# Eigenvalues from two wide bisection passes and a cubic through pivot products

## What was changed

There are two refinement passes instead of four. Each has 11 points for each eigenvalue instead of 7, two of them below the interval and two at or above its end, so 22 columns run through the recurrence. Behind the second pass the pivots q, which the last pass left, are clipped and multiplied together in 16 groups of 16 rows; ratios of the products at neighbouring points give the characteristic polynomial at four points around the eigenvalue; a cubic goes through them and three Newton steps find its root. The weight preparation and everything after lam stay as they were.

```diff
-PASSES = 5
+EDGES = MSEC + 4
+PASSES = 3
+NEWTON = 3
+ROWS_PER_PRODUCT = 16
...
-        F_CUT = T2 * MSEC
+        F_CUT = T2 * EDGES
...
-                for t in range(T2):
-                    last = v.tensor_scalar(lam[:, t:t + 1], width[:, :], (MSEC + 1) / 2.0, lo[:, t:t + 1], ALU.mult, ALU.add)
+                ch.link(TS(q[:, :, 0:F_CUT], q[:, :, 0:F_CUT], PIVOT_LIMIT, -PIVOT_LIMIT, ALU.min, ALU.max))
+                rows = N
+                while rows > GROUPS:
+                    rows //= 2
+                    ch.link(TT(q[:, 0:rows, 0:F_CUT], q[:, 0:2 * rows:2, 0:F_CUT], q[:, 1:2 * rows:2, 0:F_CUT], ALU.mult))
+                ch.link(v.tensor_single_scalar(q[:, 0:GROUPS, 0:F_CUT], q[:, 0:GROUPS, 0:F_CUT], NO_ZERO, ALU.add))
+                p_at = q[:, 0:GROUPS, 0:F_CUT].rearrange("p g (t s) -> p g t s", t=T2)
+                for t in range(T2):
+                    last = ch.mark(v.reciprocal(inv_p[:, :, t, :], p_at[:, :, t, 0:EDGES - 1]))
+                ch.reach(last)
+                for t in range(T2):
+                    last = ch.mark(TT(ratio_p[:, :, t, :], inv_p[:, :, t, :], p_at[:, :, t, 1:EDGES], ALU.mult))
+                ch.reach(last)
+                ch.link(TS(ratio_p[:, :, :, :], ratio_p[:, :, :, :], RATIO_LIMIT, -RATIO_LIMIT, ALU.min, ALU.max))
+                groups = GROUPS
+                while groups > 1:
+                    groups //= 2
+                    ch.link(TT(ratio_p[:, 0:groups, :, :], ratio_p[:, 0:groups, :, :], ratio_p[:, groups:2 * groups, :, :], ALU.mult))
...
+                for n, values in enumerate((here[:, :, 0:S], here[:, :, 1:S + 1], here[:, :, 2:S + 2], x_at[:, :, 1:S + 1], x_at[:, :, 2:S + 2],
+                                            cnt_at[:, :, 1:S + 1])):
+                    last = ch.mark(TT(picked[:, n, :, :], values, own[:, :, :], ALU.mult))
+                ch.reach(last)
+                ch.link(v.tensor_reduce(ends[:, :, :], picked[:, :, :, :], AX.X, ALU.add))
...
+                ch.link(TT(c1[:, :], c1[:, :], c3[:, :], ALU.subtract))
...
+                for _ in range(NEWTON):
+                    r = root_s[:, :]
+                    v_val = ch.mark(TT(val[:, :], c3[:, :], r, ALU.mult))
+                    v_slope = ch.mark(TT(slope[:, :], c33[:, :], r, ALU.mult))
+                    ch.reach(v_val)
+                    v_val = ch.mark(TT(val[:, :], val[:, :], c2[:, :], ALU.add))
+                    ch.reach(v_slope)
+                    v_slope = ch.mark(TT(slope[:, :], slope[:, :], c22[:, :], ALU.add))
...
+                    ch.link(STT(val[:, :], val[:, :], 1.0, slope[:, :], ALU.add, ALU.mult))
+                    ch.link(TT(r, r, val[:, :], ALU.subtract))
+                    ch.link(TS(r, r, 0.0, 1.0, ALU.max, ALU.min))
+                ch.link(TT(gap[:, :], right, left, ALU.subtract))
+                ch.link(TT(gap[:, :], gap[:, :], root_s[:, :], ALU.mult))
+                last = TT(lam[:, :], gap[:, :], left, ALU.add)
```

More of the change, by code:

```diff
@@ L18 @@
 MSEC = 7
-PASSES = 5
+EDGES = MSEC + 4
+PASSES = 3
+NEWTON = 3
+ROWS_PER_PRODUCT = 16
+PIVOT_LIMIT, RATIO_LIMIT, NO_ZERO = 1e15, 1e6, 1e-37
 LEVELS = 8
@@ L25 @@
 CONSTS = [("ident", T2 * (N + PAD)), ("below", T2 * (N + PAD)), ("above", T2 * N), ("level", T2 * N),
-          ("causal", T2 * N), ("col_index", N), ("row_index", T2), ("sections", MSEC), ("grid", GRID_POINTS), ("ones", P)]
+          ("causal", T2 * N), ("col_index", N), ("row_index", T2), ("sections", EDGES), ("grid", GRID_POINTS), ("ones", P)]
 CONST_W = sum(w for _, w in CONSTS)
@@ L40, in constants @@
         "grid": np.arange(P)[:, None] * GRID_POINTS + np.arange(GRID_POINTS)[None] + 1,
-        "sections": np.broadcast_to(np.arange(1, MSEC + 1)[None], (P, MSEC)), "ones": np.ones((P, P)),
+        "sections": np.broadcast_to(np.arange(-1, EDGES - 1)[None], (P, EDGES)), "ones": np.ones((P, P)),
     }
@@ L556, in build @@
         F = GRID_POINTS
-        F_CUT = T2 * MSEC
+        F_CUT = T2 * EDGES
+        F_MAX = max(F, F_CUT)
         HALF = N // 2
@@ L561, in build @@
         AHEAD = 32
-        q = sb("q", [P, N, F])
+        q = sb("q", [P, N, F_MAX])
         lo = sb("lo", [P, T2])
         width = sb("width", [P, 1])
[L565 to L570, removed]
+        xs = sb("xs", [P, F_MAX])
+        nxs = sb("nxs", [P, F_MAX])
+        rec = sb("rec", [P, 2, F_MAX])
+        neg = sb("neg", [P, 2, CHUNK, F_MAX])
+        flags = sb("flags", [P, 2, CHUNK, F_MAX])
+        cnt = sb("cnt", [P, F_MAX])
         below_i = sb("below_i", [P, N])
@@ L574, in build @@
         lam = sb("lam", [P, T2])
+        GROUPS = N // ROWS_PER_PRODUCT
+        inv_p = sb("inv_p", [P, GROUPS, T2, EDGES - 1])
+        ratio_p = sb("ratio_p", [P, GROUPS, T2, EDGES - 1])
+        own = sb("own", [P, T2, MSEC + 1])
+        picked = sb("picked", [P, 6, T2, MSEC + 1])
+        ends = sb("ends", [P, 6, T2])
+        falls, root_s, gap, c1, c2, c3, c22, c33, val, slope = (sb(n, [P, T2]) for n in (
+            "falls", "root_s", "section_gap", "c1", "c2", "c3", "c22", "c33", "val", "slope"))
         GRID = P * F + 1
@@ L737, in _ @@
                     for t in range(T2):
-                        last = v.tensor_scalar(xs[:, t * MSEC:(t + 1) * MSEC], c["sections"], width[:, :], lo[:, t:t + 1], ALU.mult, ALU.add)
+                        last = v.tensor_scalar(xs[:, t * EDGES:(t + 1) * EDGES], c["sections"], width[:, :], lo[:, t:t + 1], ALU.mult, ALU.add)
                     ch.link(last)
@@ L741, in _ @@
                     for t in range(T2):
-                        last = v.tensor_scalar(hit[:, t, :], cnt[:, t * MSEC:(t + 1) * MSEC], c["row_index"][:, t:t + 1], None, ALU.is_le)
+                        last = v.tensor_scalar(hit[:, t, :], cnt[:, t * EDGES + 2:t * EDGES + 2 + MSEC], c["row_index"][:, t:t + 1], None, ALU.is_le)
                     ch.link(last)
@@ L746, in _ @@
                     ch.link(v.tensor_single_scalar(width[:, :], width[:, :], 1.0 / (MSEC + 1), ALU.mult))
-                for t in range(T2):
-                    last = v.tensor_scalar(lam[:, t:t + 1], width[:, :], (MSEC + 1) / 2.0, lo[:, t:t + 1], ALU.mult, ALU.add)
+                dve.sem_clear(b_s)
+                ch = Chain(dve, b_s)
+                TT, TS, STT = v.tensor_tensor, v.tensor_scalar, v.scalar_tensor_tensor
+                ch.link(TS(q[:, :, 0:F_CUT], q[:, :, 0:F_CUT], PIVOT_LIMIT, -PIVOT_LIMIT, ALU.min, ALU.max))
@@ new lines, in _ @@
+                for t in range(T2):
+                    last = ch.mark(TS(own[:, t, :], c["sections"][:, 1:MSEC + 2], nhit[:, t:t + 1], None, ALU.is_equal))
+                ch.reach(last)
+                x_at = xs[:, 0:F_CUT].rearrange("p (t s) -> p t s", t=T2)
+                cnt_at = cnt[:, 0:F_CUT].rearrange("p (t s) -> p t s", t=T2)
+                here, S = ratio_p[:, 0, :, :], MSEC + 1
+                for n, values in enumerate((here[:, :, 0:S], here[:, :, 1:S + 1], here[:, :, 2:S + 2], x_at[:, :, 1:S + 1], x_at[:, :, 2:S + 2],
+                                            cnt_at[:, :, 1:S + 1])):
+                    last = ch.mark(TT(picked[:, n, :, :], values, own[:, :, :], ALU.mult))
@@ new lines, in _ @@
+                ch.reach(last)
+                ch.link(v.tensor_reduce(ends[:, :, :], picked[:, :, :, :], AX.X, ALU.add))
+                before, p1, after, left, right, below_left = (ends[:, n, :] for n in range(6))
+                ch.link(v.reciprocal(before, before))
+                ch.link(TT(after, after, p1, ALU.mult))
+                ch.link(TT(c2[:, :], p1, before, ALU.add))
+                ch.link(TS(c2[:, :], c2[:, :], 0.5, -1.0, ALU.mult, ALU.add))
+                ch.link(STT(c3[:, :], p1, -3.0, after, ALU.mult, ALU.add))
@@ new lines, in _ @@
+                ch.link(TT(c3[:, :], c3[:, :], before, ALU.subtract))
+                ch.link(TS(c3[:, :], c3[:, :], 1.0 / 6.0, 0.5, ALU.mult, ALU.add))
+                ch.link(STT(c1[:, :], p1, -1.0, c2[:, :], ALU.add, ALU.subtract))
+                ch.link(TT(c1[:, :], c1[:, :], c3[:, :], ALU.subtract))
+                v.tensor_single_scalar(c22[:, :], c2[:, :], 2.0, ALU.mult)
+                v.tensor_single_scalar(c33[:, :], c3[:, :], 3.0, ALU.mult)
+                v.tensor_single_scalar(falls[:, :], p1, 0.0, ALU.is_lt)
@@ new lines, in _ @@
+                ch.link(TS(root_s[:, :], p1, 0.0, -1.0, ALU.min, ALU.mult))
+                ch.link(v.tensor_single_scalar(root_s[:, :], root_s[:, :], 1.0, ALU.add))
+                ch.link(v.reciprocal(root_s[:, :], root_s[:, :]))
+                ch.link(TT(val[:, :], c["row_index"], below_left, ALU.is_gt))
+                ch.link(TT(root_s[:, :], root_s[:, :], val[:, :], ALU.subtract))
+                ch.link(TT(root_s[:, :], root_s[:, :], falls[:, :], ALU.mult))
+                ch.link(TT(root_s[:, :], root_s[:, :], val[:, :], ALU.add))
@@ new lines, in _ @@
+                for _ in range(NEWTON):
[6 more added lines that the diff above has]
```

(17 more changed lines are left out.)

## What the kernel has to compute

```python
def _L1_gnn_ref(features, A, W1, b1, W2, b2):
    deg = jnp.sum(A, axis=0) + jnp.sum(A, axis=1) - jnp.diagonal(A)
    d_inv_sqrt = jnp.where(deg > 0, jax.lax.rsqrt(deg), 0.0)
    L = jnp.diag(deg) - A
    L_norm = d_inv_sqrt[:, None] * L * d_inv_sqrt[None, :]
    _, U = jnp.linalg.eigh(L_norm)
    agg = jnp.einsum('mn,bnd->bmd', U.T, features)
    h = jax.nn.relu(agg @ W1 + b1)
    out = h @ W2 + b2
    return jnp.einsum('nm,bmd->bnd', U, out)

x = _layernorm(x + _L0_gnn_ref(...))
x = _layernorm(x + _L1_gnn_ref(...))
x = _layernorm(x + _L2_gnn_ref(...))
x = _layernorm(x + _L3_gnn_ref(...))
```

## Where the time went without the edit

| | |
|---|---|
| median of 3 runs | 2623.09 us (2620.32 to 2623.52) |
| profiled execution, its time | 2623.09 us |
| profiled execution, its span | 2621.4 us |
| VectorE busy | 1913.7 us (73%) |
| TensorE busy | 1774.8 us (68%) |
| ScalarE busy | 852.8 us (33%) |
| GpSimd busy | 255.7 us (10%) |

### Profiler output for the unedited kernel

The page is one execution under the profiler, slowest core; times in us unless marked ns, Lnnn a source line. Parts: engine busy times, 40 slices in busy tenths (PEclk is TensorE's granted clock), DMA queues, the critical chain, the costliest instruction groups (busy, mean ns, idle before and its releaser), DMA issues. The chain is left out here.

```text
span 2621.4 us, 39790 instructions
## 1 busy us (share of the span) xinstructions
PE 1774.8 (68%) x10972; PEld 1519.4 (58%) x10972; DVE 1913.7 (73%) x10217; ACT 852.8 (33%) x2704; POOL 255.7 (10%) x367
## 2 busy tenths in 40 slices
PE   6888888999999300000005047689899898999987
PEld 6887888888888200000004036568777776877876
DVE  6888888888888899898899967744453635546354
ACT  2333333344444300000001025434444353444534
POOL 0000000000000242232222002200000101001010
PEclk9999999999999655555557568899999999999999
DMA  0000000000000100000000002100000000000000
GB/s 28 1 2 1 2 1 2 2 2 1 2 2 2 54 0 0 1 0 1 1 0 1 1 9 64 56 9 14 3 16 0 16 0 16 16 0 16 0 8 8
DMA packets 23017, 23.25 MB, mean 9 GB/s; under 512 B 1584, under 2 KB 19664, under 8 KB 22736
## 3 DMA queue, kind: packets, MB, share of 16 engines
q1 hardware_dynamic: 20304, 13.15, 1.7%
q0 software_dynamic: 2560, 8.39, 1.0%
HBM read 13.15 MB, written 8.39 MB: 8 GB/s over the span
## 5 line engine op out<-in xcount | busy, mean ns | idle before, releaser
L275 PE MATMUL bank<-const 128*128 128x128 f32 x2404 | 376.8, 285 | 2.5 <-PEq L149 2.5
L275 PEld LDWEIGHTS bank<-const 128*128 128x128 f32 x2404 | 311.9, 193 | 2.6 <-issue 2.5
L709 DVE SCALAR_TENSOR_TENSOR q<-rec,nb,q 128x14 f32<-128x14 f32 (+1 forms) x1270 | 276.8, 257 | 0.0
L1452 ACT ACTIVATE gate<-bank,gbias 128x128 f32<-128x128 f32 (+3 forms) x576 | 208.8, 433 | 180.7 <-PE bank L1407 134.0
L705 DVE RECIPROCAL rec<-q 128x14 f32<-128x14 f32 (+1 forms) x1270 | 247.8, 237 | 11.8 <-DVE q L709 1.4
L816 PE MATMUL bank<-tq,const 128*128 128x1 f32 x2 | 0.6, 362 | 367.0 <-DVEq L896 367.0
L816 PEld LDWEIGHTS bank<-tq,const 128*128 128x128 f32 x2 | 0.5, 313 | 367.1 <-DVEq L896 367.1
L304 PE MATMUL bank<-R,A 128*128 128x128 f32 x1278 | 186.4, 277 | 1.3 <-DVE A L486 0.4
L1393 PE MATMUL bank<-hcur,WihT 128*128 128x128 f32 (+2 forms) x768 | 182.1, 399 | 0.0
L304 PEld LDWEIGHTS bank<-R,A 128*128 128x128 f32 x1278 | 163.3, 192 | 3.9 <-DVE A L486 3.9
L1393 PEld LDWEIGHTS bank<-hcur,WihT 128*128 128x128 f32 x768 | 151.9, 200 | 18.8
(11 more groups left out here) (365 smaller groups left out, 4036.8 us busy)
## 6 DMA issues: line engine op xcount, KB each, us to landing
xnext<-in_x SPq DMA_DIRECT2D x16, 256.0 KB, 3.1
x_scratch<-x1out POOLq DMA_DIRECT2D x16, 256.0 KB, 3.6
xin<-x_scratch SPq DMA_DIRECT2D x16, 256.0 KB, 2.7
out<-yout POOLq DMA_DIRECT2D x16, 256.0 KB, 2.8
const<-in_consts SPq DMA_DIRECT2D x1, 1495.5 KB, 6.3
adjN<-in_adj SPq DMA_DIRECT2D x1, 256.0 KB, 6.5
wqkv<-in_L_gnn_Wqkv SPq DMA_DIRECT2D x1, 192.0 KB, 7.1
W<-in_L_gnn_W SPq DMA_DIRECT2D x2, 64.0 KB, 3.0
```

Source lines behind the costliest of these rows:

```text
L275: mm(banks[7][:, 0, 0:P], ones, ident1, start=True, stop=True)
L709: done[side] = ch.mark(v.scalar_tensor_tensor(q[:, r, 0:points], rec[:, side, 0:points], nb2[:, max(r, r + side):max(r, r + side) + 1], q[ ...
L1452: A_(gate[g][k][:, 0:width_], fl(banks[4 * g + k])[:, 0:width_], ACT.Tanh if k == G_ else ACT.Sigmoid, bias=gbias[:, (p - 1) * GATES + k:( ...
```

## Measured

Run time went down by 5.3%.

The changed kernel takes 2482.35 us (median of 4 runs, 2481.21 to 2483.36) beside 2622.4 us for the kernel before, measured alongside: a ratio of 0.9467, 95% interval 0.945 to 0.9483.

What follows compares the result with a forecast made beforehand. VectorE was taken to bound the bisection stage: passes fall from about 365 to about 210 us, giving back 155 us; less a tail of about 29 us, the net gain is about 126 us, hence 2497 us, range 2486 to 2509 us.

Steps and rivals of the forecast that it cites:

- That VectorE bounds the stage, and that lam's readers wait for it: Bisection stage: VectorE, running pivot recurrence steps, is the bound; the eigenvectors wait for lam, so all 155 us lie on the path.
- That four passes cover about 365 us and each is worth its period of 92.1 us: Refinement passes before the change: one takes 92.1 us, four with one loop turn fewer than passes about 365 us.
- That a pass of 22 columns costs 106.6 us: New refinement pass: 92.1 us plus 12.9 us for some 16 chunks and about 1.6 us for wider other operations.
- That the tail costs about 29 us: VectorE work behind the last pass: clip, products, small dependent operations and an allowance make about 29 us.
- The clip of 5632 numbers: In the tail on VectorE: costs up to 6 us, at near 1.06 ns a number.
- The operations on two columns: In the tail: some 60 dependent operations at about 0.22 us each, independent ones overlapping, make 11 to 12 us.
- The products: In the tail on VectorE: four halving products, 5280 numbers together, cost 5.6 to 6 us.
- the operations between: In the tail: reciprocals, ratios, clips and masked picks, put at 5 us as an allowance.
- The feared way to a slower kernel: Tail code behind the loop: some 50 of roughly 85 instructions each wait 3.1 us, adding 155 us: 2652 us; slower 0.02.

## Looking back

### Why the prediction was right about the direction and short of the size

**The main cause.** The kernel became faster because refinement passes on VectorE were the whole of the path through this stage and two of four are gone. Three versions give the ledger; lam holds the eigenvalues. With two of the old passes only and nothing added, the kernel took 2439.3 us, 185.4 us less than the kernel before beside it. Widening those two passes from 14 to 22 columns, still without the cubic, brought it to 2458.53 us, 19.2 us back. The tail of products, cubic and Newton steps then gives 2482.35 us, 23.8 us more; this last time is from another series, in which the kernel before was 2.3 us faster. The traces agree: from the start of the first pass to lam ready are 365.6 us before, 181.6 us with two narrow passes, 201.3 us with two wide ones and 225.4 us with the tail, that is -184.0, +19.7 and +24.1 us.

**That VectorE bounds the stage, and that lam's readers wait for it: right.** The first reader of lam moved from 1376.5 to 1235.9 us and everything behind it kept its length, 1244.9 and 1245.2 us. TensorE rests 140 us less, but that changes nothing: its granted clock is 0.50 of full speed, 1.2 GHz and the lower of its two levels, through the stage in both traces, and in the 199.1 us from lam's first reader on the mean is 0.66 before and 0.65 after.

**That four passes cover about 365 us and each is worth its period of 92.1 us: right.** Two fewer gave 184 us.

**That a pass of 22 columns costs 106.6 us: wrong, 102.1 us.** A step of the recurrence is two reciprocals and two multiply-adds, and GpSimd counts the signs in chunks of eight steps. The failed step of the forecast is the one that took a chunk at 22 columns as halfway between 14 and 30 columns, 6.08 us; it takes 5.78 us. The difference of 0.30 us over some 16 chunks is 4.8 us a pass, and the pass came out 4.5 us shorter than forecast; the two passes took 201 us in place of 210. The trace of the kernel before has both widths from which it was taken, 30 columns and then 14 (start us, duration us, instruction):

```profile
941.16 1.20 POOL L646 TENSOR_TENSOR neg<-neg,flags 128x480 f32<-128x480 f32 x1
941.42 1.14 DVE L709 SCALAR_TENSOR_TENSOR q<-rec,nb,q 128x30 f32<-128x30 f32 x2
942.48 0.53 DVE L705 RECIPROCAL rec<-q 128x30 f32<-128x30 f32 x2
...
945.42 0.53 DVE L705 RECIPROCAL rec<-q 128x30 f32<-128x30 f32 x2
...
1221.75 0.48 DVE L709 SCALAR_TENSOR_TENSOR q<-rec,nb,q 128x14 f32<-128x14 f32 x2
...
1222.42 0.79 DVE L709 SCALAR_TENSOR_TENSOR q<-rec,nb,q 128x14 f32<-128x14 f32 x2
1222.50 0.69 POOL L646 TENSOR_TENSOR neg<-neg,flags 128x224 f32<-128x224 f32 x1
1223.14 0.35 DVE L705 RECIPROCAL rec<-q 128x14 f32<-128x14 f32 x2
...
1225.95 0.36 DVE L705 RECIPROCAL rec<-q 128x14 f32<-128x14 f32 x2
```

Two things bend the line. The undisturbed step is 0.563 us at 14 columns (the median; here five steps from 1223.14 to 1225.95), 0.628 at 22 and 0.735 at 30 (four from 942.48 to 945.42); in a version with 38 columns it was 0.843 us. The middle of 0.563 and 0.735 is 0.649, which is 0.021 us too much, or 0.17 us over eight steps. The rest of a chunk is 0.77 us at 14 columns (5.27 less eight times 0.563), 0.76 at 22 and 1.01 at 30; the middle lies 0.13 us too high. Adding both gives the 0.30 us. This rest is the signal to GpSimd and the stalls of multiply-adds beside it. The pair that meets an addition takes 0.42 us more than an undisturbed one at 14 columns, 0.52 at 22 and 0.77 at 30; at 14 columns a second pair, beside a comparison, takes 0.48 us, which adds 0.11. What is left for the signal is 0.24 us at each width. With the additions on GpSimd taken out, a chunk of 22 columns took 5.27 us, that is eight plain steps and 0.25 us.

**That the tail costs about 29 us: wrong by 4.8 us, it takes 24.2 us.** Two terms were too large. The clip of 5632 numbers was priced at up to 6 us, like an operation with two tensor inputs, and took 3.09 us: 0.55 ns a number against the 1.06 ns of the comparison over 7680 that served as the price. The Trainium skill, "VectorE: DVE Perf Modes", section "Mode 2×_2P", states that an operation with one tensor input can use both read ports and pass two fp32 numbers a cycle, and that one with two tensor inputs cannot; the trace agrees, with 0.55 ns a number for the clip and 6.24 us for the 5280 products. The operations on two columns were put at 11 to 12 us and took 8.9 us (1226.52 to 1235.38): a dependent one follows the last after 0.195 us, not 0.22, and a Newton step of 13 runs in 1.65 us, since value and slope overlap. The products (6.24 us against 5.6 to 6) and the operations between (5.9 us against an allowance of 5) cost a little more than forecast.

**The feared way to a slower kernel, waits for code behind the loop: did not occur.** The loop's turn waits 3.28 us, once; of the 85 operations of the tail none shows an idle time over 0.31 us before it. With the tail taken out, the wait before lam's first reader was 0.53 us as with it.

So both misses have the same sign, about 9 us in the passes and 5 us in the tail, and together they are nearly all of the 14.65 us between 2497 and 2482.35 us. The range reached 11 us downward, enough for either miss and not for both.

### What to carry to other kernels

In this serial recurrence over short rows a step's time grew far less than its numbers: going from 14 to 22 columns, 57% more numbers, cost 11% more time a pass. In such a case look whether width and a closed form at the end can replace passes: here the wider passes and the tail together cost 44 us (19.7 and 24.1) against the 184 us of the two passes that went. When the cost at a new width is taken from two known ones, break the period up first, into the plain step, the signal and the collision with another engine, and ask of each how it grows; one straight line through the sum was 5% off, and straight lines through each part would add up to the same. Price a one-input sweep by a one-input row and a strided reduction by a strided one.

### What the runs showed of the hardware that was not expected

A VectorE multiply-add with two SBUF inputs that starts while GpSimd adds two tensors stands until that addition ends: the pair takes 0.88 us instead of 0.36 at 22 columns, 1.14 at 30 and 1.42 at 38, while the additions take 0.95, 1.20 and 1.46 us. With the additions taken out, the long pairs are gone. Beside GpSimd's comparisons with zero, which take as long (1.27 us for two at 22 columns), no pair stands until the comparison ends, but some are held, by 0.15 us at most: at 14 columns one pair in each chunk takes 0.48 us, at 22 columns 2 of the 56 pairs beside comparisons alone take 0.45 and 0.47 us, at 30 columns 4 of 30 take 0.40 to 0.52 us, and at 38 all keep 0.37 to 0.38 us. Nearly all that are held begin within 0.2 us of a comparison's start; why is not shown. The Trainium skill, "SBUF — State Buffer", section "Who interferes with whom", has VectorE operations with two SBUF inputs contend with any GpSimd instruction that reads SBUF, the later one blocked fully; the trace agrees for the additions and not for the comparisons, where the longest pair took 0.52 us beside comparisons of 0.8 us each.

A reduction whose summed numbers lie 30 floats apart costs 1.9 ns a number (10.71 us for 5632); the reduction over 7680 that lie side by side takes 8.15 us, 1.06 ns each. The two also differ in how many sums they make (22 of 256 numbers, 256 of 30), so that the spacing is the cause is likely and not isolated. The version without GpSimd's additions, which frees the multiply-adds of these stalls, has three such reductions; they took 36 us where 21 us were reckoned, and these 15 us are most of the 17 us by which its one run, 2488.75 us, missed the 2472 us expected.
